# First values under their own semaphore, last query stores on two queues, output bias added batch by batch

### What is the reference?

```python
def _L1_xattn_ref(query, key, value, W_q, b_q, W_k, b_k, W_v, b_v, W_o, b_o):
    Q = _split_heads(query @ W_q.T + b_q)
    K = _split_heads(key @ W_k.T + b_k)
    V = _split_heads(value @ W_v.T + b_v)
    scores = jnp.einsum('bhqd,bhkd->bhqk', Q, K) / jnp.sqrt(jnp.float32(D_K))
    probs = jax.nn.softmax(scores, axis=-1)
    attn = jnp.einsum('bhqk,bhkd->bhqd', probs, V)
    attn = attn.transpose(0, 2, 1, 3).reshape(B, S, D_MODEL)
    return attn @ W_o.T + b_o
...
x = x + _L1_xattn_ref(_layernorm(x, axis=-1), ctx_1024, ctx_1024, ...)
x = x + _L1_ffn_ref(_layernorm(x, axis=-1), ...)
```

### Which lines change?

The semaphore `ones_done` of `ffn_up` is dropped and its count goes into `pad_done`. In `ffn_down` the high part of the last batch's queries is stored by ScalarE's queue. In `heads` the values of the first two groups count on a semaphore of their own, which TensorE waits for ahead of the first product with values (L1854) instead of the first score product; the bias row is loaded first; and GpSimd's eight additions of the bias move from one run at the start into its program behind step 40 of their batch.

```diff
@@ ffn_down
+    def send_queries(eng, b, parts, c):
+        for part in parts:
+            eng.dma_start(m["q_scr"][b, part, :, NH // KC * c:NH // KC * (c + 1)].rearrange("d h s -> h d s"),
+                          q1(b, part, c).bitcast(F32)).then_inc(q1_out[b % 2], 16)
+
@@ ffn_down, sync
                     sp.wait_ge(s["q_lo"], KC * b + c + 1)
-                    for part in range(2):
-                        sp.dma_start(m["q_scr"][b, part, :, NH // KC * c:NH // KC * (c + 1)].rearrange("d h s -> h d s"),
-                                     q1(b, part, c).bitcast(F32)).then_inc(q1_out[b % 2], 16)
+                    send_queries(sp, b, (1,) if b == B - 1 else (0, 1), c)
@@ ffn_down, scalar
                                          bias=m["bq1"][:, c:c + 1]).then_inc(s["q_hi"], 1)
+                    if b == B - 1:
+                        act.wait_ge(s["q_hi"], KC * b + c + 1)
+                        send_queries(act, b, (0,), c)
@@ heads
+BIAS_AT = 40
@@ heads, sync
+                here = s["early_values"] if n < EARLY else stack_in[g]
                 sp.dma_start(values[:, g, :, :], m["v_scr"][b:b + 1, g].rearrange("o (t p) w -> p (o t) w", p=P))\
-                    .then_inc(stack_in[g], 16)
+                    .then_inc(here, 16)
...
+            sp.dma_start(bo_row, A["L1_xattn_b_o"].partition_broadcast(P)).then_inc(s["bo_in"], 16)
             for g in range(EARLY):
                 load_values(0, g)
...
-            sp.dma_start(bo_row, A["L1_xattn_b_o"].partition_broadcast(P)).then_inc(s["bo_in"], 16)
@@ heads, vector
-                    if b == 1:
-                        dve.wait_ge(s["x_biased"], B)
+                    dve.wait_ge(s["x_biased"], b)
@@ heads, gpsimd
             pool.wait_ge(s["bo_in"], 16)
-            for b in range(B):
-                nc.gpsimd.tensor_tensor(x[:, b * ST:(b + 1) * ST, :], x[:, b * ST:(b + 1) * ST, :],
-                                        bo_row.unsqueeze(1).broadcast_to([P, ST, D]), ALU.add).then_inc(s["x_biased"], 1)
             for st, b in timeline():
+                if st == BIAS_AT and attends(b):
+                    nc.gpsimd.tensor_tensor(x[:, b * ST:(b + 1) * ST, :], x[:, b * ST:(b + 1) * ST, :],
+                                            bo_row.unsqueeze(1).broadcast_to([P, ST, D]), ALU.add).then_inc(s["x_biased"], 1)
@@ heads, tensor
-                        pe.wait_ge(stack_in[g], STACK_IN * (b + ahead // STEPS + 1))
+                        pe.wait_ge(stack_in[g], STACK_IN * (b + ahead // STEPS + 1) - 16 * (g < EARLY))
...
+                        if group == 0:
+                            pe.wait_ge(s["early_values"], 16 * EARLY)
                         wait(pe, s["out_done"], group)
```

More of the change, by code:

```diff
@@ L859, in ffn_up @@
     raw_in, raw_hi, raw_lo, chain_s, pad_done = (sem(f"up_{k}") for k in ("raw_in", "raw_hi", "raw_lo", "chain", "pad_done"))
-    ones_done = sem("up_ones_done")
     passed = {k: sem(f"up_passed_{k}") for k in ("sp", "act", "dve")}
@@ L973, in _ @@
             quantise(0)
-            dve.wait_ge(pad_done, 2)
+            dve.wait_ge(pad_done, 3)
             with dve.Fori(0, B - 1) as b:
@@ L980, in _ @@
         def _(pool):
-            nc.gpsimd.memset(ones[:, :], 1.0).then_inc(ones_done, 1)
-            pool.wait_ge(ones_done, 1)
+            nc.gpsimd.memset(ones[:, :], 1.0).then_inc(pad_done, 1)
+            pool.wait_ge(pad_done, 1)
             nc.gpsimd.memset(h[I_LAST:P, IC - 1, 0:S], 0.0).then_inc(pad_done, 1)
-            pool.wait_ge(pad_done, 1)
+            pool.wait_ge(pad_done, 2)
             pool.wait_ge(int_done, 1)
             nc.gpsimd.memset(h[I_LAST:P, IC - 1, S:], 0.0).then_inc(pad_done, 1)
-            pool.wait_ge(pad_done, 2)
+            pool.wait_ge(pad_done, 3)
             def cut(n):
@@ L1032, in batch @@
                         transposes(b + 1)
-            pe.wait_ge(ones_done, 1)
+            pe.wait_ge(pad_done, 1)
             on_pe(pe)
@@ L1389, in heads @@
     stats, mv, rs, var_eps = sb("stats", [P, ST, 6]), sb("mv", [P, ST, 2]), sb("rs", [P, ST]), sb("var_eps", [P, ST])
-    names = ("const_in", "bo_in", "x_biased", "shift_in", "split_done", "gated", "s2_full", "exp_done", "burst_done", "out_done",
+    names = ("const_in", "early_values", "bo_in", "x_biased", "shift_in", "split_done", "gated", "s2_full", "exp_done", "burst_done", "out_done",
              "s1_full", "max_done", "shared_full", "shared_hi", "shared_free", "half_full", "long_free",
```

### What did one profiled run look like?

One profiled execution on the slowest core, in us unless ns is written; L12 is line 12 of the kernel. 1 busy time (PEld: TensorE's weight loads), 2 busy tenths in 40 slices (PEclk: granted clock), 3 DMA queues, 4 the chain that ended last, 5 costly groups with the idle time before them and its releaser, 6 DMA issues.

```text
span 1126.4 us, 19897 instructions
## 1 busy us (share of the span) xinstructions
PE 947.1 (84%) x6610; PEld 603.6 (54%) x6610; DVE 845.4 (75%) x1716; ACT 676.7 (60%) x1160; POOL 286.4 (25%) x301
## 2 busy tenths in 40 slices
PE   1799999999277477769998999999999999999990
PEld 0688777778132145534444555555555555554660
DVE  5488888888779858857788687786877878785237
ACT  4345665565378679313676677666677667676523
POOL 3114545445242244416000010111101111020204
PEclk9999999999689879975999999999999999999995
DMA  7633333233001104341222212122122122210004
GB/s 226 207 109 105 99 106 89 87 117 99 10 28 37 32 7 140 119 120 41 69 67 70 53 55 69 51 56 64 47 67 62 45 70 53 54 36 2 1 5 149
DMA packets 76428, 82.35 MB, mean 73 GB/s; under 512 B 41152, under 2 KB 55360, under 8 KB 76352
## 3 DMA queue, kind: packets, MB, share of 16 engines
q1 hardware_dynamic: 74608, 79.20, 24.2%
q10 hardware_dynamic: 1744, 2.16, 0.6%
HBM read 54.34 MB, written 26.48 MB: 72 GB/s over the span
## 4 chain that ended last, share of the span: by engine, by line
PE 44%; DVE 7%; ACT 3%; issue 1%; DMA 0%; POOL 0%; POOLq 0%; ACTq 0%; DVEq 0%
PE banks L1811 13%; PE banks L1854 10%; PE banks L1833 10%; PE banks L1842 3%; DVE heads_minus_max L1606 3%; PE banks L1901 2%; PE banks L1821 2%; ACT heads_prob L1490 2%; PE banks L1870 1%; PE banks L1876 1%; DVE xwo L1712 1%; PE banks L1865 1%; DVE heads_stats L1640 1%; DMA heads_values<-v_scratch 0%; DVE heads_xn L1652 0%
## 5 line engine op out<-in xcount | busy, mean ns | idle before, releaser
L1606 DVE TENSOR_REDUCE heads_minus_max<-banks 128x1 f32<-128x512 f32 x512 | 339.8, 687 | 112.1 <-PE banks L1842 106.7
L1490 ACT ACTIVATE heads_prob<-banks 128x512 f32<-128x512 f32 x512 | 296.1, 597 | 179.2 <-PE banks L1833 174.3
L1854 PE MATMUL banks<-heads_prob,heads_values 128*32 128x512 f32 x1024 | 138.1, 612 | 0.0
L1842 PE MATMUL banks<-k_stack,q_stack 48*128 48x512 f32 x256 | 111.7, 463 | 10.8 <-DMA heads_values<-v_scratch 9.7
L1842 PE MATMUL banks<-heads_k_stack,heads_q_stack 48*128 48x512 f32 x256 | 111.2, 459 | 4.5 <-DVE heads_minus_max L1606 4.4
L1833 PE MATMUL banks<-q_stack,k_stack 50*128 50x512 f32 x256 | 108.2, 447 | 1.7 <-ACT heads_prob L1490 1.7
L1833 PE MATMUL banks<-heads_q_stack,heads_k_stack 50*128 50x512 f32 x256 | 102.4, 430 | 5.4 <-ACT heads_prob L1490 4.7
L1752 POOL TENSOR_TENSOR heads_gate_i<-heads_gate_i,heads_gate_g 128x1024 f32<-128x1024 f32 x7 | 16.9, 2410 | 260.8 <-ACT heads_gate_g L1521 260.8
L1833 PEld LDWEIGHTS banks<-q_stack,k_stack 50*128 50x128 f32 x256 | 46.1, 190 | 64.7 <-ACT heads_prob L1490 45.1
L1811 PE MATMUL banks<-heads_x_parts,weights 64*128 64x512 f32 x504 | 76.0, 403 | 0.4 <-ACT heads_gate_i L1521 0.4
L1833 PEld LDWEIGHTS banks<-heads_q_stack,heads_k_stack 50*128 50x128 f32 x256 | 45.2, 184 | 57.2 <-ACT heads_prob L1490 48.3
(11 more groups left out here) (276 smaller groups left out, 1953.0 us busy)
## 6 DMA issues: line engine op xcount, KB each, us to landing
mask_in<-in_mask SPq DMA_DIRECT2D x8, 1024.0 KB, 5.3
k_scratch<-attend_k SPq DMA_DIRECT2D x64, 128.0 KB
q_scratch<-h SPq DMA_DIRECT2D x32, 256.0 KB
v_scratch<-attend_v SPq DMA_DIRECT2D x32, 168.0 KB, 6.2
heads_values<-v_scratch SPq DMA_DIRECT2D x32, 168.0 KB
ctx_in<-in_ctxT SPq DMA_DIRECT2D x8, 512.0 KB, 6.3
x<-in_x SPq DMA_DIRECT2D x8, 512.0 KB, 5.9
k_stack<-k_scratch SPq DMA_DIRECT2D x32, 128.0 KB
```

The costliest lines, as they stand in the source:

```text
L1490: nc.scalar.activation(prob[:, kc % 2, head, :], s2[st % 2], ACT.Exp, scale=0.25).then_inc(s["exp_done"], 1)
L1606: nc.vector.tensor_reduce(minus_max[:, tile, head:head + 1], s1[st % 2], AX_X, ALU.max, negate=True).then_inc(s["max_done"], 1)
L1842: nc.tensor.matmul(s1[st % 2], q_st[g][at, slot, tile * P:(tile + 1) * P], k_st[g][at, slot, :], start=True, stop=True).then_inc(s["s1_ful ...
L1854: last = nc.tensor.matmul(out_bank[32 * j:32 * j + 32, :], values[:, g, kc, VW * j:VW * j + 32], prob[:, kc % 2, j, :], start=(kc == 0), s ...
```

### How fast was the old version?

| | before |
|---|---|
| time, median of 3 runs (lowest to highest) | 1132.75 us (1128.26 to 1136.16) |
| the profiled execution: its own time / its span | 1128.15 us / 1126.4 us |
| busy share TensorE / VectorE / ScalarE / GpSimd | 84% / 75% / 60% / 25% |
| last product of `ffn_down` ends; first product of `heads` starts | 480.8; 490.57 us |
| granted TensorE clock 494 to 498, 502 to 506, 506 to 526, 530 to 534 us | 0.50, 0.99, 0.50, 1.00 |
| L1619 on VectorE, 32 times: least / median / most | 175 / 176 / 2280 ns |
| L1652 on VectorE, 28 times: least / median / most | 401 / 407 / 484 ns |
| L1743 on GpSimd, 8 times: least / median / most | 2344 / 2355 / 2368 ns |

### What did the forecast say?

It took TensorE's order as the path, delayed by waits for values and VectorE. Start -6.0, additions moved away -2.3, stalls +10.5 gave +2.2 us, so 1135 us, range 1125 to 1144 us.

### Faster or slower?

Run time went up by 2.0%.

| | before | after |
|---|---|---|
| time, median (lowest to highest) | 1134.45 us (1128.26 to 1139.59, 4 runs) | 1153.38 us (1147.08 to 1162.81, 4 runs) |
| ratio after / before | | 1.0199, 95% interval 1.0154 to 1.0244 |
| the profiled execution: time / span | 1128.15 / 1126.4 us | 1162.81 / 1161.0 us |
| first product of `heads` | 490.57 us | 484.81 us |
| reciprocal root of batch 1 (step 29) starts | 606.99 us | 597.24 us |

The change costs 2%. The profiled execution after is the longest of its four, so sums from its trace are larger than the 18.9 us between the medians. The four executions after took the longer, the lower their mean granted clock: 1147.08, 1149.66, 1157.11 and 1162.81 us at 0.937, 0.931, 0.926 and 0.921. In the kernel after, some lines have other numbers: L1606 is L1613, L1842 is L1848, L1652 is L1658, L1738 is L1744, L1743 is L1750 and L1758 is L1764.

The account below looks back on a forecast made before the run.

Parts of the forecast that it names:

- The place of the addition: Step 40 only a place in GpSimd's program; addition follows straight behind L1738, in batch 2 from 677.99 to about 680.3 us.
- The stall: One of two L1652 operations held until the addition ends: about 2.0 us, batch 1 about 1.2 us, 13 us in all.
- The cost of a stall: In the batches, 80% of the 13 us of VectorE stalls reaches TensorE's order: 10.5 us.
- The half clock: At the start of heads, half clock from 506 to 530 us may become shorter or longer, some 5 us either way.
- The start: Start of heads: 6.0 us gained by starting earlier, about 2.3 us by moving the additions away.
- the early start: Start of heads: the 5.59 us wait for values goes, two store queues give perhaps 0.4 us; 6.0 us gained.
- the additions that leave it: Start of heads: additions from 505 to 524 us delay VectorE's L1619 and L1617; moving them returns about 2.3 us.
- The shift rows: Start of heads: shift rows and later loads still land a few us ahead of their use.
- batch 0's addition: In batch 0 of heads, the moved addition meets nothing, so no stall is counted.
- The way to end slower: All 13 us of stalls reach the path and half clock lasts some 5 us longer: 1144.5 us; slower by over 1%: 0.09.

### Why was the prediction wrong, and where it was right?

The prediction was 1135 us, practically no change, within 1125 to 1144 us. The time was 1153.4 us, 2.0% slower.

The main cause: in seven batches GpSimd's addition of the bias holds up VectorE's layer-norm operations by 13.4 us in all, TensorE stands idle behind each of these stalls, and its clock then falls to half, for up to about 17 us. The 28 normalising operations took 24.1 us after and 10.7 us before, which gives the 13.4 us. In the profiled execution the batches lose 43.0 us, and the remaining 29.6 us go with the half clock. TensorE's own times agree: for the same 3660 recorded products it was busy 483.68 us after and 451.18 us before, 32.5 us longer, and its idle time grew by 10.5 us (its waits for VectorE's row maxima grew by 13.4 us, from 3.0 to 16.4, and other waits shrank). With the addition placed behind step 6 of the batch instead of step 40 and nothing else different, the stalls and the half clock are gone from the batches and the kernel takes 1118.9 us, 1.1% under the kernel before.

- **The place of the addition: right.** The prediction said that step 40 is only a place in GpSimd's program, and that the addition would follow straight behind the state cut of step 30 and meet the normalising operations. In batch 2 it starts at 670.54 us, just as the cut that began at 669.30 us and took 1.29 us ends.
- **The stall: right in size.** Predicted were 2.0 us in batches 2 to 7 and 1.2 us in batch 1. The pair of operations took 2.85 us in place of 0.81 (2.04 us more), and 1.89 in place of 0.73 (1.16 us) in batch 1. In batch 2 the pair ended at 673.11 us, 0.16 us behind the addition. That they wait until the addition ends agrees with the Trainium skill, "SBUF — State Buffer", section "SBUF: two separate sides": VectorE and GpSimd share a port pair that is an exclusive lock for a whole instruction, for a VectorE operation in a two-port mode or with two SBUF inputs. Reductions out of PSUM took 686 ns on average in the batches before and 687 ns after.
- **The cost of a stall: wrong, and this is the step that failed.** The prediction took 80% of the 13 us as the cost, 10.5 us, and put the clock in the batches at nothing. TensorE's extra idle time was indeed 10.5 us, but the batches lost 43.0 us in the profiled execution (by the medians some 28.7 us, an estimate from the 18.9 us between them and the lead of 9.75 us): in batches 2 to 6 a batch of 68.80 us became 73.1 or 77.2 us for a stall of 2.04 us. The term left out is the clock. Behind 2.29 us of idle TensorE in batch 2 the granted clock fell from 1.00 (2.4 GHz) to 0.50 (1.2 GHz) and stayed there for about 17 us, in which time products took longer (a score product 0.79 us and not 0.49). The Trainium skill, "TensorE: Matmul & The Clock Gate", Part 1, says that "the default state is throttled, and activity releases the throttle", and names these two levels; the windows here agree. The same part, where it speaks of a kernel's start, puts the penalty of the ramp under 1% of a typical kernel's span; here 29.6 of 1161.0 us, 2.5%, go with the half clock in the batches, since it comes anew in each.
- **That the pause is enough by itself** was shown without GpSimd: the kernel before with about 2.07 us of extra VectorE work at the same place in each batch took 1174.5 us, 42.5 us more for 14.5 us of pauses, with the same half clock behind them.
- **The half clock was looked for in the wrong place.** The prediction named it only at the start of the block, as 5 us either way. There it indeed ended sooner (full clock from 512 us, before from 530 us).
- **The start: about right in sum, by luck.** Predicted were 6.0 us from the early start and 2.3 us from the additions that leave it, 8.3 us together; by step 29 of batch 1 the lead was 9.75 us. Neither part had its predicted size. With the additions put back at the start and the rest of the change kept, the first product came 6.43 us earlier, but at step 29 of batch 1 only 2.65 us of that remained. The shift rows, which were to land in time, did not: TensorE waited 1.94 us for them, and two VectorE operations still met additions. That kernel took 1128.8 us, only 0.27% under the kernel before. With the bias moved alone, on the kernel before, the lead was 7.02 us, and the clock was full from 500 us, where the kernel before ran at half from 506 to 530 us. And batch 0's addition, which was to meet nothing, met the copy of the identity (2.22 us in place of 0.23), because the memset ahead of it ended at 496.7 us and not at 494 us.
- **The way to end slower** that the prediction named, 1144.5 us with the full 13 us on the path and 5 us more of half clock at the start, was right in direction and short for the same reason. Its sum is also off by 2 us: 1132.75 - 6.0 - 2.3 + 13 + 5 gives 1142.5 us.

What stays open: how long the half clock lasts, and when an idle stretch brings it. By the granted clock it lasted about 7 us or about 17 us in batches 2 to 6 (73.1 and 77.2 us) and 13.6 us in batch 7, although the stall was the same 2.04 us. In batch 1 it lasted 3.4 us with the whole change and about 10 us with the bias moved alone, behind idle stretches of 1.82 and 1.80 us.

### What carries over to other kernels?

A short stall of the engine that feeds TensorE is to be priced with the clock behind it: here a stall of 2 us by the addition cost 4.3 to 8.4 us of a batch. Work on an engine without steps of its own runs where its waits let it, not at the step it is written behind; so look what stands on the neighbouring engine at that moment, and move a GpSimd operation on SBUF away from VectorE's SBUF operations, beside work that reads PSUM, where it cost nothing here.

### What was not expected of the hardware?

- One idle stretch of 1.8 to 2.6 us in TensorE, in a stretch that was dense before and behind it (in batch 2 after, 3.42 and 3.47 us busy in the 4 us windows ahead of it, 4.00 us behind), brought the granted clock from 1.00 to 0.50, seven times out of seven both with the additions and with the pauses alone. Before, the longest wait of TensorE for VectorE's reductions in the steps was 0.64 us, and the clock stayed at 1.00.
- The length of an idle stretch does not settle it alone. Near the end of the kernel TensorE stands idle for 1.92 or 1.93 us ahead of the same 24 products in all six traces: in five the clock then fell to 0.50 and the products took 4.31 to 4.60 us, in the kernel before it stayed at 1.00 and they took 3.06 us. And with the additions put back at the start it fell once in the steps, in batch 1, behind no wait over 0.64 us.
- Once at half clock, in batch 2 after, TensorE was busy 3.75 to 4.00 us of every 4 us and yet stayed there for up to about 17 us.
- In batches 2 to 6 the same pause gave two lengths of half clock, in turn from batch to batch, and the same two lengths in three different kernels (77.2 and 73.1 us a batch).
